# One-hot products for the first expert's last rows, an early gather for the others, and gates made after the gather

## The diff under test

- In the attention turns of VectorE, the places of batch i-2 come ahead of the softmax sums, and the residual and choice of batch i-1 come at the end of the turn. On TensorE `values` moves to the end of a turn. The gates, and the scale of the norm, are no longer made per batch: a row carries its shifted logits, mean and variance instead, and both are made from the gathered rows.
- The first expert's input isn't gathered whole. Its rows of batches 0 to 5 are loaded early; those of batches 6 and 7 are added in PSUM by products with one-hot matrices. All other experts are still gathered after the last scatter.
- Output 0 is put between hidden 0 and hidden 1 on TensorE, the products of ones between the phases go, w2 of expert 0 is split on VectorE and w1 of expert 1 on GpSimd.

```diff
 # VectorE, a turn
                 maxima(k, j)
-                if not second:
-                    residual(k - 1, j)
...
-                    shift_logits(k - 1, j)
-                    choose(k - 1, j)
+                    place(k - 1, j, late=last)
+                    slots_of(k - 1, j)
                 sums(k, j)
+                probabilities(k, j)
                 if not first and not last:
                     query_low(*after(k, j))
-                probabilities(k, j)
...
-                if not second:
-                    place(k - 1, j)
-                    finish_rows(k - 1, j)
+                    for part in (residual, shift_logits, choose):
+                        part(*((k, 0) if j == 1 else (k - 1, 1)))
 # VectorE, after the turns
+            peeled(B - 2, slots_of)
+            onehots(0)
...
+            peeled(B - 1, place, late=True)
+            dve.wait_ge(place_step, 4 * B)
+            onehots(1)
+            peeled(B - 1, slots_of)
+            dve.wait_ge(early_in, 16)
+            late_norm(2, sl_early)
...
-            split_w1(1, 1)
-            for n in range(2):
-                peeled(n, gathered)
...
+            w2_piece(0)
+            w2_piece(1)
+            peeled(0, hidden_low, part=[0])
+            w2_piece(2)
+            peeled(0, hidden_low, part=[1])
+            w2_piece(3).then_inc(w2_split, 1)
...
+            slot_var(0, 0, 4)
+            dve.wait_ge(rstd_g_ready, 1)
+            peeled(1, gathered)
...
+            peeled(1, hidden_low)
+            slot_gate(1, 4, NT)
+            peeled(2, gathered_low)
+            split_w1(2, 0)
 # TensorE, a turn (not the first or the last) and after the turns
+                transpose_prob(*previous)
+                        counts(k - 1, j)
                     query(*after(k, j))
-                if not first:
-                    attention_out(*previous, 0)
...
+                attention_out(*previous, 0)
+                attention_out(*previous, 1)
+                if not last:
+                    values(k, j)
...
-            keep_warm(WARM_LAST)
+            keep_warm(WARM_TAIL, ps_pT)
+            peeled(B - 1, counts, late=True)
+            def dispatch(n):
+                for t in range(2):
+                    pe.wait_ge(xn2_ready, 2 * n + t + 1)
+                    pe.wait_ge(onehot_ready, 2 * n + t + 1)
+                    for c in range(DC):
+                        nc.tensor.matmul(ps_x0[c], xn2[n][:, t, chunk[c]], onehot[n][:, t, :], start=n == t == 0, stop=False)
+            def dispatch_early():
+                pe.wait_ge(xs0_ready, 1)
+                for c in range(DC):
+                    for t in range(2):
+                        step = nc.tensor.matmul(ps_x0[c][:, t * P:(t + 1) * P], xs[0][:, t, chunk[c]], ident, start=False, stop=t == 1)
...
-            keep_warm(WARM_BETWEEN)
-            peeled(0, gather_T)
-            peeled(1, gather_T)
             peeled(0, hidden)
-            pairs(pe, 0, E - 3, expert)
+            peeled(0, expert_out, first=True)   # the transposes of expert 1 inside it, ahead of its last pass
+            peeled(1, hidden)
+            peeled(2, gather_T)
+            peeled(1, expert)
+            pairs(pe, 2, E - 3, expert)
 # ScalarE, after the turns
+            split_w2(0, 0)
+            split_w1(1, 1, which=[0])
+            late_rows(0)
...
+            split_w1(1, 1, which=[1])
+            late_rows(1)
+            early_rows()
+            first_gathered_T()
...
+            peeled(1, hidden, w2_next=(1, 1))
+            peeled(2, gathered_T)
+            split_w1(2, 0)
+            peeled(1, expert)
 # GpSimd, after the turns
+            late_rstd(0)
+            late_rstd(1)
+            pool.wait_ge(early_in, 16)
+            late_rstd(2)
+            peeled(B - 2, scatter_rows)
             peeled(B - 1, scatter_rows)
-            split_w2(0, 0)
+            pool.wait_ge(w2_split, 1)
+            split_w1(1, 1)
+            slot_rstd(0, 0, 4)
 # the queue of SyncE, after the turns
+            load_slots(1, 0)
...
+            sp.dma_start(w2_in_sb[:, :, :], w2_view[1]).then_inc(w2_in, 16)
+            for e in range(2, E):
+                load_slots(e, 1)
             sp.wait_ge(w1_split, 2)
             sp.dma_start(w1_in_sb[:, :, :], w1_view[2]).then_inc(w1_in, 16)
```

More of the change, by code:

```diff
@@ L49 @@
 X_GROUPS = ((0, 2), (2, 4), (4, 6), (6, 8), (8, 12), (12, NT))
-WARM_UP, WARM_LAST, WARM_BETWEEN = 10, 4, 36
+WARM_UP, WARM_TAIL = 10, 3
+EARLY = B - 2
 OFF = 1e30
@@ L484, in expert @@
                 scatter_y(k, j)
-            pairs(pool, 0, E - 3, expert)
+            peeled(0, scatter_y)
+            split_w2(1, 1)
+            peeled(1, expert)
+            pairs(pool, 2, E - 3, expert)
             peeled(E - 2, expert)
@@ L505, in three_passes @@
                     second = (a_h, b_l) if last == "stationary" else (a_l, b_h)
+                    if before_pair and c % 2 == 0:
+                        before_pair(c // 2)
                     nc.tensor.matmul(out_ap, a_h, b_h, start=c == 0, stop=False)
@@ L548, in scores, with values @@
                 step.then_inc(s_made, 1)
-            def values(k, j):
+            def values(k, j, last=False):
                 i = 2 * k + j
                 wait(pe, x_logit_ready, i)
+                wait(pe, count_read, EARLY - 1 if last else i - 1)
                 for t in range(2):
@@ L577, in attention_out @@
                     wait(pe, x2_ready, i)
-                    wait(pe, norm_step, 9 * (i - 1) + 1)
+                    wait(pe, logit_ready, i)
+                    if isinstance(k, int) and i == 0:
+                        pe.wait_ge(b_ready, 1)
                 for c in range(2):
@@ L584, in attention_out, with counts @@
                     step.then_inc(o_first_made, 1)
[L586 to L594, removed]
+            def counts(k, j, late=False):
+                i = 2 * k + j
+                pe.wait_ge(chosen_ready, i + 1)
+                wait(pe, before_ready, i)
+                if late:
+                    pe.wait_ge(count_read, i)
+                else:
+                    pe.wait_ge(x_logit_ready, i + 2)
+                ps = ps_count_late if late else ps_count
+                nc.tensor.matmul(ps[:, 0, :], upper, chosen[:, 0, :], start=True, stop=False)
+                nc.tensor.matmul(ps[:, 0, :], ones[:, :], before[j][:, :], start=False, stop=True)
+                nc.tensor.matmul(ps[:, 1, :], upper, chosen[:, 1, :], start=True, stop=False)
+                nc.tensor.matmul(ps[:, 1, :], ones[:, :], chosen[:, 0, :], start=False, stop=False)
+                nc.tensor.matmul(ps[:, 1, :], ones[:, :], before[j][:, :], start=False, stop=True).then_inc(count_made, 1)
             def batch(k, j, first=False, second=False, last_but_one=False, last=False):
@@ L714, in expert_out @@
                                         [(h_high[j][:, f, own], h_low[j][:, f, own]) for f in range(FC)],
-                                        [(w2_high[j][:, f, :], w2_low[j][:, f, :]) for f in range(FC)])
+                                        [(w2_high[j][:, f, :], w2_low[j][:, f, :]) for f in range(FC)],
+                                        before_last=(lambda: peeled(1, gather_T)) if first and t == 1 else None,
+                                        before_pair=(lambda q: pe.wait_ge(h_split, q + 1)) if first and t == 0 else None)
                     if last or t == 1:
@@ L816, in batch, with split_w, split_w1 @@
                 values(k, j)
-                if not second:
-                    gate_exp(k - 1, j)
-            def split_w(high, loaded, raw, ready, n, j):
+            def split_w(high, loaded, raw, ready, n, j, which=range(2)):
                 act.wait_ge(loaded, 16 * (n + 1))
                 parts = raw.shape[1] // 2
-                for part in range(2):
+                for part in which:
                     half = slice(part * parts, (part + 1) * parts)
                     nc.scalar.activation(high[j][:, half, :], raw[:, half, :], ACT.Copy).then_inc(ready, 1)
-            def split_w1(n, j):
-                split_w(w1_high, w1_in, w1_in_sb, w1_high_ready, n, j)
+            def split_w1(n, j, **which):
+                split_w(w1_high, w1_in, w1_in_sb, w1_high_ready, n, j, **which)
             def split_w2(n, j):
@@ L880, in expert @@
                     split_w1(e + 2, j)
-            split_w1(1, 1)
-            peeled(0, gathered_T)
+            peeled(0, hidden)
+            gates(0, 0, 4)
             peeled(1, gathered_T)
-            peeled(0, hidden)
-            pairs(act, 0, E - 3, expert)
+            gates(1, 4, NT)
+            peeled(1, hidden, w2_next=(1, 1))
+            peeled(2, gathered_T)
+            split_w1(2, 0)
+            peeled(1, expert)
+            pairs(act, 2, E - 3, expert)
             peeled(E - 2, expert, two_on=False)
@@ L1148, in gathered_low, with hidden_low @@
```

(64 more changed lines are left out.)

294 lines of the change are left out of this document (160 added, 134 removed).

## What the kernel has to compute

```python
# x: 8 batches of 16 x 16 positions, 256 channels = 2048 tokens
x = x + conv(_ln_c(x), Wq, bq, Wk, bk, Wv, bv, Wo, bo, sigma)   # attention along rows and along columns, per batch
t = tokens(x)
t = t + ffn(_ln_t(t), wg, w1, w2)

def ffn(n, wg, w1, w2):              # 8 experts, 256 -> 1024 -> 256, capacity 2048 / 8 = 256 tokens each
    gates = softmax(n @ wg); idx = argmax(gates)
    loc = cumsum(one_hot(idx), axis=0) - 1        # a token's place in its expert, in token order
    keep = loc < 256
    h = relu(dispatched[e] @ w1[e]); y = h @ w2[e]
    return gate * y, put back at the token (0 where not kept)
```

## Baseline

| | |
|---|---|
| time, median of 3 runs | 207.53 us (206.57 to 208.48) |
| span of the profiled execution | 204.0 us |
| TensorE busy | 185.1 us (91%) |
| VectorE busy | 146.6 us (72%) |
| ScalarE busy | 105.4 us (52%) |
| GpSimd busy | 102.8 us (50%) |
| the chain that ended last, by engine | PE 64%, DVE 22%, issue 5%, DMA 3% |

### Profiler output for the unedited kernel

How to read it: one execution, slowest core, us unless ns; L and a number is a source line. 1 busy time by engine, 2 the same in 40 slices (tenths; PEclk the granted TensorE clock), 3 DMA queues, 4 the chain that set the end, 5 groups by cost and what they waited for, 6 DMA issues and landing times.

```text
span 204.0 us, 4341 instructions
## 1 busy us (share of the span) xinstructions
PE 185.1 (91%) x1404; PEld 176.7 (87%) x1404; DVE 146.6 (72%) x460; ACT 105.4 (52%) x246; POOL 102.8 (50%) x101
## 2 busy tenths in 40 slices
PE   7799399999999985959799999999999999999990
PEld 7699399998798883849789999999999999999980
DVE  0579998898999999776956584866858496465510
ACT  2368367888678644235043927538192653826000
POOL 3327574246456357558400636639183663918351
PEclk9999889999999999676999999999999999999997
DMA  5799750103712211331387639192753909271010
GB/s 186 210 394 346 223 193 0 56 0 72 292 51 83 69 60 53 105 127 51 104 310 240 178 105 345 32 367 79 235 228 113 348 16 345 96 205 42 3 55 33
DMA packets 23294, 30.86 MB, mean 151 GB/s; under 512 B 2559, under 2 KB 20113, under 8 KB 23280
## 3 DMA queue, kind: packets, MB, share of 16 engines
q1 hardware_dynamic: 20704, 25.81, 38.5%
q0 software_dynamic: 1616, 4.02, 5.5%
q10 hardware_dynamic: 960, 0.85, 1.2%
HBM read 22.57 MB, written 8.45 MB: 152 GB/s over the span
## 4 chain that ended last, share of the span: by engine, by line
PE 64%; DVE 22%; issue 5%; DMA 3%; ACT 2%; SPq 1%; POOLq 1%; POOL 1%; DVEq 0%; ACTq 0%
PE banks_v L506 7%; PE banks_v L513 7%; PE banks_v L507 7%; DVE w_low L1143 4%; PE bank_q L513 3%; PE bank_pT L513 3%; PE bank_pT L506 3%; PE bank_pT L507 3%; DMA wg_sb<-in_L_ffn_wg 3%; PE bank_q L506 3%; PE bank_s L513 3%; PE bank_s L506 3%; PE bank_s L507 3%; PE bank_q L507 3%; PE banks_o L580 2%
## 5 line engine op out<-in xcount | busy, mean ns | idle before, releaser
L456 POOL TENSOR_TENSOR w_low<-w_in_sb,w_high 128x1024 fp32r<-128x1024 f32 x16 | 38.4, 2421 | 17.1 <-ACT w_high L826 16.8
L478 POOL DMA_INDIRECT out<-y,goal x16 | 15.7, 979 | 35.5 <-DVE y L1134 29.1
L826 ACT ACTIVATE w_high<-w_in_sb 128x1024 fp32r<-128x1024 f32 x32 | 31.9, 1052 | 1.4 <-DMA w_in_sb<-in_L_ffn_w 1.4
L1143 DVE TENSOR_TENSOR w_low<-w_in_sb,w_high 128x1024 fp32r<-128x1024 f32 x14 | 28.1, 2044 | 4.5 <-ACT w_high L826 4.3
L426 POOL DMA_INDIRECT slots<-row,slot x14 | 14.2, 1016 | 18.1 <-DVE slot L1086 16.1
L870 ACT ACTIVATE h_high<-bank_xT 128x512 fp32r<-128x512 f32 x8 | 4.8, 597 | 28.5 <-PE bank_xT L513 28.5
L644 PE MATMUL bank_xT<-ones_wide 128*128 128x128 f32 x100 | 17.8, 360 | 1.1 <-DVE ones_wide L893 1.1
L580 PE MATMUL banks_o<-v_sb,pT 128*128 128x264 f32 x64 | 18.1, 411 | 0.6 <-DVE logit L1021 0.5
L644 PEld LDWEIGHTS bank_xT<-ones_wide 128*128 128x128 f32 x100 | 17.2, 272 | 1.1 <-DVE ones_wide L893 1.1
L506 PE MATMUL banks_v<-w_high,h_high 128*128 128x256 f32 x64 | 15.9, 287 | 0.0
L507 PE MATMUL banks_v<-w_high,h_low 128*128 128x256 f32 x64 | 15.7, 283 | 0.0
(11 more groups left out here) (200 smaller groups left out, 614.5 us busy)
## 6 DMA issues: line engine op xcount, KB each, us to landing
w_in_sb<-in_L_ffn_w SPq DMA_DIRECT2D x16, 1024.0 KB
slots<-empty SPq DMA_DIRECT2D x1, 2080.0 KB, 13.7
sl<-slots SPq DMA_DIRECT2D x8, 260.0 KB, 3.2
out<-row SPq DMA_DIRECT2D x7, 256.0 KB
sl<-in_x SPq DMA_DIRECT2D x4, 256.0 KB, 6.0
sl<-in_x SPq DMA_DIRECT2D x2, 512.0 KB, 8.8
table_in<-in_tables SPq DMA_DIRECT2D x1, 292.0 KB, 6.3
w_in_sb<-in_L_conv_Wq ACTq DMA_DIRECT2D x1, 256.0 KB, 3.5
```

What stands on the lines that cost most here:

```text
L456: step = nc.gpsimd.tensor_tensor(w2_low[j][:, half, :], w2_in_sb[:, half, :], w2_high[j][:, half, :].bitcast(f32), ALU.subtract)
L478: nc.gpsimd.indirect_dma_start(out_rows, bass.IndirectOffsetOnAxis(ap=goal[j][:, c:c + 1].bitcast(u32), axis=0), y[j][:, c, :], None, boun ...
L826: nc.scalar.activation(high[j][:, half, :], raw[:, half, :], ACT.Copy).then_inc(ready, 1)
L1143: step = nc.vector.tensor_tensor(w1_low[j][:, c, :], w1_in_sb[:, c, :], w1_high[j][:, c, :].bitcast(f32), ALU.subtract)
```

## Expected

TensorE was taken to bound the kernel from about 101 us, so an earlier hidden 0 and few gaps count. From 207.5 us, 2 at hidden 2 and 1.5 in the attention turns come off: 204.0 us, range 200.0 to 208.0.

## Measured

New time over old: 1.036, so slower.

| | before | after |
|---|---|---|
| time, median (4 runs each) | 207.98 us (206.57 to 208.48) | 215.97 us (214.15 to 216.61) |
| ratio, 95% interval | | 1.036 (1.0282 to 1.0437), slower |
| span of the profiled execution | 204.0 us | 212.3 us |

A forecast was written before the change was run, and what follows sets the result against it.

The forecast's parts named there:

- One-hots and early rows bring hidden 0 to 95, 8 us earlier.: After the last choice: one-hots, four products, early rows and two copies take about 6 us, so hidden 0 starts near 95.
- 1 us is lost to the lower clock at hidden 0.: TensorE at the beginning of hidden 0: with fewer products of ones it may run at the lower clock level, 1 us lost.
- The transposes of expert 1 cost about 1 us.: TensorE at expert 1: transposes still wait for scatter, load, GpSimd's split of w1 and the norm figures, about 1 us.
- TensorE waits about 4 us ahead of hidden 2, for w1's high halves behind a copy; 2 us of the lead remain.: Ahead of hidden 2: copies 1 us, high halves 2.0, last low half 1 to 2; start near 119.5 instead of 121.5.
- Behind hidden 2 the order is the old one: From hidden 2 on: the order is as before the change, so some 2 of the 8 us remain.
- The attention turns gain 1.5 us.: Attention turns: fewer small VectorE operations, and the last softmax no longer behind a residual and choice with its 1.8 us copy.
- The danger: VectorE waits some 1 us in each of six turns, adding 6 us instead of gaining 1.5: 211 us; slower chance 0.11.

## Afterwards

### Why the prediction was wrong

The forecast was 204.0 us; the kernel took 215.97 us against 207.98 (ratio 1.036, 1.0282 to 1.0437).

**The cause.** The first expert's products do start earlier, by 5.4 us (97.97 for 103.39), but what the second of the gathered experts needs, expert 2, comes no earlier, so TensorE idles the lead off and more: it stands 8.7 us ahead of the products of expert 2 with w1 (hidden 2), which start 5.8 us later than before (127.29 for 121.50). The clock at the lower level behind that gap costs 2 to 3 us more. The other 1.5 us lie in the attention turns.

- *"One-hots and early rows bring hidden 0 to 95, 8 us earlier."* The mechanism was right. From the last choice of an expert to hidden 0 it takes 7.2 us instead of 14.2; but the last choice itself came 1.5 us later, so 5.4 us were left.
- *"1 us is lost to the lower clock at hidden 0."* It wasn't: the granted clock was 1.00 from 96 to 122 us.
- *"The transposes of expert 1 cost about 1 us."* Nearly: TensorE waited 0.74 us for that expert's rows.
- *"TensorE waits about 4 us ahead of hidden 2, for w1's high halves behind a copy; 2 us of the lead remain."* This is the step that failed. The wait is 8.7 us. The forecast counted one copy, the high halves and one low half, and took ScalarE as free for them as soon as the transposes of expert 2 are done. Those end at 118.58, and the copy starts at 122.07: 3.5 us that the sum doesn't have. ScalarE's queue holds the exponentials of the gates ahead of the copies of hidden 1; those start at 118.27 though their first bank was done at 113.1, and two w2 halves stand in their midst. The exponentials wait for the norm figures, which before were carried in the row and are now made on GpSimd for experts 2 to 7 at once, until 117.06, behind the last of six loads; these stand behind w2 of expert 1 and land at 114.51. The scaled rows come at 117.09 where before they came at 110.83, but TensorE itself waited only 0.37 us for them. The copy of expert 2's transposes, w1's high halves and its low halves then follow one behind another for 5.2 us, where the forecast had 4 to 5. And w1 of expert 2 is loaded 7 us later than before (108.17 for 101.27), since GpSimd splits w1 of expert 1 behind the scatters and behind 3.94 us of waiting for VectorE; this became the hold when the split of w1 was moved ahead.
- *"Behind hidden 2 the order is the old one", so the rest costs the same.* It cost 2.5 us more, as the granted clock stood at 0.50 from 124 to 132 us. With 36 products of ones put into the gap hidden 2 came at the same place, the clock stayed at 1.00, the rest took 82.8 us (82.5 before the change), and the kernel took 213.19 us (212.94 to 214.41). In the traces this part is shown.
- *"The attention turns gain 1.5 us."* They lost 1.5 to 1.9 us, in the trace of the changed kernel and in nine others with its turns (61.5 to 61.9 us from turn 1 to the last choice, 59.97 before, one trace). Turns 2 to 6 lost 2.5 us, and the rest, where the last softmax was to gain, gave 0.6 back. The danger was named, waits of VectorE in each turn for scores or attention output, but as 6 us and as the less likely case. In the trace VectorE waits for ScalarE's exponentials instead, and stands idle 1.9 us more in these five turns; and the instruction that runs beside GpSimd's addition, now a copy of 128x2, pays more for it than `prob` did before (1.1 us in sum). No run varied the turns, so how much each of these costs stays open.

**One move brought hidden 2 back, but not the time.** With only w1 of expert 2 split earlier, hidden 2 came 32.5 us behind the last choice instead of 36.5 (32.3 before the change). TensorE still waited 5.1 us ahead of it and 1.5 us ahead of hidden 3, and the kernel took 212.35 us (212.09 to 214.37). The other moves each met the next hold. With the gates' exponentials moved behind the copies alone, those started on time and TensorE still waited 7.92 us, for low halves of w1 that now took 5.49 us (214.46 us). With the rows also loaded ahead of w2, the wait was 6.15 us and hidden 2 came at 33.35 us (212.46). With w1 split early, the rows loaded first and the gates behind, hidden 2 came at 32.5 us, as by the one move, and 3.7 us opened ahead of hidden 3, because w2 of expert 2 was still loaded as late as in the changed kernel (215.0). With w2 split early as well, GpSimd did that ahead of the norm figures, and TensorE waited 4.85 us for the scaled rows (214.16). With every preparation ahead and the norm figures first on GpSimd, 3.5 us of waiting were left behind 3.7 us of products of ones, and none behind hidden 2, which came at 33.2 us: 212.67 us (211.45 to 213.05), 4.0 us less from the last choice to the end than the changed kernel.

In the traces this shows that the preparation of expert 2, the split of w1 above all, sets when hidden 2 starts. The old order of the experts put back on TensorE, with products of ones added, left hidden 2 almost as late (35.7 us behind the last choice for 36.5), so the order explains at most 0.8 us. The times are weaker evidence: the interval of each of these ratios overlaps that of the changed kernel.

**What stays open.** None of these kernels reached the one before. By the ratio the nearest was the one with the gates behind and the rows loaded first (1.0199, 1.0111 to 1.0286); the one with every preparation ahead, the shortest from the last choice to the end, is 5.6 us above the kernel before measured beside it (207.04). Its traces put 0.9 us of that at hidden 2 (33.2 us behind the last choice for 32.3), 1.8 behind it, where the granted clock was 0.50 from 126 to 128 us, 1.5 in the turns, and 1.3 in an earlier start of the one trace of before. Hidden 2 is held there by two loads in a row on ScalarE: it waited 3.36 us for w2 of expert 1 and, after splitting it, 0.55 us for w1 of expert 2, and the copies of hidden 1 stand behind both. The load of that w1 starts 16.3 us behind the last choice, when GpSimd has split expert 1's (12.0 before, on VectorE); GpSimd had waited 2.71 us for VectorE before it began. Letting GpSimd begin without that wait, splitting that w1 elsewhere, and another order in the turns weren't tried.

### What to carry to other kernels

An earlier start of the bounding engine is worth only as much as the next things it needs come earlier too: follow rows, weights and buffers of the next two or three pieces of work through every queue, not only the piece that was moved. Work that is put off (norm figures and gates made after the load instead of before the store) lands on that path, and in an in-order queue it also holds what doesn't need it. When one hold is taken away, look in the same trace for the next one; and price a gap with the clock that follows it. Products of ones in a gap shorten the wait that a trace shows without moving the next piece (3.5 us of waiting behind 3.7 us of such products is a gap of 7.3), so compare when pieces start, not how long the engine waits.

### What the runs showed of the hardware

- After 8.7 us without products the granted clock was 0.50 from 124 to 132 us, in which hidden 2 began: the 1.2 GHz level; with products of ones in the same gap it was 1.00, and the stretch behind was 2.2 us shorter. The Trainium skill, "TensorE: Matmul & The Clock Gate", section "Part 1: The HAM clock gate", says that the throttled level is the default and that activity releases it; these two traces agree.
- Two w1 low halves (128x1024 each) took VectorE 2.36 us when GpSimd had no such subtraction under way. Where the two ran side by side they took longer by about as much as they overlapped: 3.32 us with 1.1 us of overlap in the changed kernel, 4.44 with 2.2 and 5.49 with 3.3 in two of the other runs, while GpSimd's own stayed at 4.66 to 4.78 us for two. The small copy of 128x2 went from 0.15 to about 1 us beside a GpSimd addition of 1.27 us; whichever instruction stands beside the addition pays: with w1 split early the copy of turn 3 took 0.15 us and the one behind it 1.20, where the changed kernel has 1.25 and 0.16. The Trainium skill, "SBUF — State Buffer", section "SBUF: two separate sides", says that the port pair that VectorE and GpSimd share is an exclusive lock held for a whole instruction; the sizes here agree with that, though the records don't show who held it.
- GpSimd's power for the norm figures took 1.04 us for 128x4 and 2.27 us for 128x12: making them late for twelve tiles at once put 2.3 us on the path where the first expert after it needed only two.
- A load of 1 MB took 8.98 us from its issue to its landing when the rows and another weight were loaded beside it (in the arrangement with every preparation ahead).
